# Two spectral layers with a residual: mode loads from another queue, a quarter of the chunks transposed on TensorE, and stores of the mixes in pairs

## The edit

Loads of y for all images but the first move from SyncE to ScalarE, in `pixels0` one group of channels at a time at steps 20, 22, 24 and 26 of an image's first half, in `pixels1` at step 9. In `pixels0` the fourth chunk of every four is no longer loaded transposed: TensorE transposes x into a bank of PSUM (`pt`) one step ahead, and VectorE copies it to `xo`. The mode sums (`sx`) lose their bank for that and use two banks of the inverse, later in the image. In the mixes two rounds are stored by one set of nine transfers. Some tables move to a pool that is freed earlier.

```diff
--- before.py
+++ after.py
@@ -401,14 +401,14 @@
         NG, CG = lay.NG, lay.CG
-        ys = t.sb("ys", [P, YS, 2, 4 * C])
+        ys = t.sb("ys", [P, 2, YS, 4 * C])
         sums, group_mm, bias_mm, root, step, centred, biased, staged, mixed, negative, folded, edged, zeroed = (t.sem(n) for n in names)
-        stored = t.sems("stored", YS)
+        stored = t.sems("stored", YS // 2)
@@ -418,12 +418,20 @@
-        def groups(row):
-            return row.rearrange("p (g n) -> p g n", g=NG)
-        def to(r, first, n):
-            return y_dram[:, r, :, first:first + n].rearrange("q g m c -> q g (m c)")
+        def groups(rows):
+            return rows.rearrange("p y (g n) -> p y g n", g=NG)
+        def to(rs, first, n):
+            return y_dram[:, rs.start:rs.stop, :, first:first + n].rearrange("q y g m c -> q y g (m c)")
+        def pair(r):
+            first = r - r % 2
+            return range(first, r + 1), slice(first % YS, first % YS + r % 2 + 1)
+        def leaves(r):
+            return r % 2 == 1 or r == R - 1
@@ -433,18 +441,20 @@
                 for r in range(R):
-                    y = r % YS
-                    sp.wait_ge(edged, 2 * (r + 1))
-                    if r == 0 and lay is L0:
-                        sp.wait_ge(biased, 2)
-                    for g in range(4):
-                        store(to(r, 4 * g, 4), groups(ys[32 * g + B:32 * g + ROW, y, 0]), y)
-                    store(to(r, 2 * S, 1), mode(yh[B:ROW, y], 0), y)
+                    if leaves(r):
+                        rs, ys_of = pair(r)
+                        y = r // 2 % 2
+                        sp.wait_ge(edged, 2 * (r + 1))
+                        if rs.start == 0 and lay is L0:
+                            sp.wait_ge(biased, 2)
+                        for g in range(4):
+                            store(to(rs, 4 * g, 4), groups(ys[32 * g + B:32 * g + ROW, 0, ys_of]), y)
+                        store(to(rs, 2 * S, 1), yh[B:ROW, ys_of].rearrange("p y (g m c) -> p y g m c", g=NG, m=4)[:, :, :, 0], y)
                         early[r](sp)
-                for y in range(YS):
-                    sp.wait_ge(stored[y], 16 * STORES * len(range(y, R, YS)))
+                for y in range(YS // 2):
+                    sp.wait_ge(stored[y], 16 * STORES * len(range(2 * y, R, YS)))
@@ -485,15 +495,17 @@
                     if r >= YS:
-                        act.wait_ge(stored[y], 16 * STORES * (r // YS))
+                        act.wait_ge(stored[r // 2 % 2], 16 * STORES * (r // YS))
                     act.wait_ge(negative, r + 1)
-                    nc.scalar.activation(mode(ys[0:ROW, y, 0], 0), mode(py[0:ROW, z, 0, 0:4 * C], 0), ACT.Copy).then_inc(edged, 1)
-                    nc.scalar.activation(mode(ys[0:ROW, y, 1], 0), mode(yh[0:ROW, y], 0), ACT.Copy, scale=-1.0).then_inc(edged, 1)
-                    act.wait_ge(edged, 2 * (r + 1))
-                    for g in range(4):
-                        act.dma_start(to(r, S + 4 * g, 4), groups(ys[32 * g:32 * g + RI * B, y, 1])).then_inc(stored[y], 16)
+                    nc.scalar.activation(mode(ys[0:ROW, 0, y], 0), mode(py[0:ROW, z, 0, 0:4 * C], 0), ACT.Copy).then_inc(edged, 1)
+                    nc.scalar.activation(mode(ys[0:ROW, 1, y], 0), mode(yh[0:ROW, y], 0), ACT.Copy, scale=-1.0).then_inc(edged, 1)
+                    if leaves(r):
+                        rs, ys_of = pair(r)
+                        act.wait_ge(edged, 2 * (r + 1))
+                        for g in range(4):
+                            act.dma_start(to(rs, S + 4 * g, 4), groups(ys[32 * g:32 * g + RI * B, 1, ys_of])).then_inc(stored[r // 2 % 2], 16)
@@ -539,8 +551,8 @@
                     dve.wait_ge(negative, r + 1)
-                    nc.vector.tensor_tensor(ys[:, y, 0], yh[:, y], py[:, z, 0, 0:4 * C], ALU.add)
-                    nc.vector.scalar_tensor_tensor(out=ys[:, y, 1], in0=yh[:, y], scalar=-1.0, in1=py[:, z, 0, 0:4 * C],
+                    nc.vector.tensor_tensor(ys[:, 0, y], yh[:, y], py[:, z, 0, 0:4 * C], ALU.add)
+                    nc.vector.scalar_tensor_tensor(out=ys[:, 1, y], in0=yh[:, y], scalar=-1.0, in1=py[:, z, 0, 0:4 * C],
@@ -725,11 +737,12 @@
     SUB = 4
+    FOURTH = 4
     TSLOTS, LAG = 8, 2
-    MODES_IN = {5: (0, 1), 6: (2, 3)}
@@ -739,26 +752,32 @@
         u = t.sb("u", [P, HALF, ROWS, C])
-        sx = t.ps("sx", [P, 512])
+        xo = t.sb("xo", [P, 2, BANK])
+        pt = t.ps("pt", [P, BANK])
         xt_loaded = t.sems("xt_loaded", TSLOTS)
-        names = ("pixels", "silu", "added", "summed", "t_copied", "squared", "reduced", "folded", "final", "u_loaded", "modes", "kept")
-        pixels, silu, added, summed, t_copied, squared, reduced, folded, final, u_loaded, modes, kept = (t.sem(n) for n in names)
+        names = ("pixels", "silu", "added", "summed", "t_copied", "squared", "reduced", "folded", "final", "u_loaded", "modes", "kept",
+                 "turned", "turned_copied")
+        (pixels, silu, added, summed, t_copied, squared, reduced, folded, final, u_loaded, modes, kept,
+         turned, turned_copied) = (t.sem(n) for n in names)
+        ROOM = PER - PER // FOURTH
-        APART, START = 6, (0, 7)
+        SPACING = ((0, 5), (7, 6))
         sums_at, high_at, low_at = [], [], []
-        for first in START:
+        for first, APART in SPACING:
             assert max(low_at[-1]) < STEPS
-        MODES_AT = {16 + 8 * n + i: (n, i) for n in range(2) for i in range(4)}
-        KEEP_AT = {20: 0, 28: 1}
+        Y_AT = {20 + 2 * g: g for g in range(lay.NG)}
+        MODES_AT = {22 + 4 * n + i: (n, i) for n in range(2) for i in range(4)}
+        KEEP_AT = {26: 0, 30: 1}
+        sx = [G.ps[:, n] for n in range(2)]
@@ -774,6 +793,17 @@
             return slice(a * BANK, (a + 1) * BANK)
+        def by_tensor(s):
+            return s % FOURTH == FOURTH - 1
+        def place(n):
+            return BLK * (n - n // FOURTH)
+        def turn_count(b, half, i):
+            return SB * (PER // FOURTH * b + UNIT // FOURTH * half + i // SB // FOURTH) + i % SB
@@ -781,16 +811,16 @@
-                def xt_load(b, n, a):
-                    m = BLK * n + a
-                    sp.dma_start(xt[:, m % TSLOTS], xt_dram[b, n, :, a]).then_inc(xt_loaded[m % TSLOTS], 16)
+                def xt_load(b, m):
+                    n = m // BLK + m // BLK // (FOURTH - 1)
+                    sp.dma_start(xt[:, m % TSLOTS], xt_dram[b, n, :, m % BLK]).then_inc(xt_loaded[m % TSLOTS], 16)
-                    v, m = divmod(BLK * (PER * b + n) + a + TSLOTS, BLK * PER)
-                    if v < B:
+                    v, m = divmod(BLK * ROOM * b + place(n) + a + TSLOTS, BLK * ROOM)
+                    if v < B and not by_tensor(n):
                         sp.wait_ge(pixels, J * (BLK * (PER * b + n) + a + 1))
-                        xt_load(v, m // BLK, m % BLK)
+                        xt_load(v, m)
@@ -825,15 +855,13 @@
                             load(v, ahead)
-                        if s in MODES_IN and new is not None:
-                            G.load(sp, new, MODES_IN[s])
                 for m in range(TSLOTS):
-                    xt_load(0, m // BLK, m % BLK)
+                    xt_load(0, m)
@@ -858,13 +886,22 @@
+                def turn(b, half, i):
+                    n, (a, j) = UNIT * half + i // SB, divmod(i % SB, J)
+                    if i % SB == 0:
+                        pe.wait_ge(loaded[n % SLOTS], 16 * (PER // SLOTS) * b + 16 * (n // SLOTS) + 16)
+                    count = turn_count(b, half, i)
+                    if not is_first(count):
+                        pe.wait_ge(turned_copied, count)
+                    for c in range(4):
+                        tr = nc.tensor.transpose(pt[:, c * P:(c + 1) * P], x[:, n % SLOTS, j, a * BANK + c * P:a * BANK + (c + 1) * P], k["ident"][:])
+                    tr.then_inc(turned, 1)
                         pe.wait_ge(u_loaded, 32 * (v + 1))
-                        if not (is_first(v) and n == 0):
-                            pe.wait_ge(kept, 2 * v + n)
                     xis = range(KN // 2 * n + 2 * i, KN // 2 * n + 2 * i + 2)
-                    mm = modes_of(nc, sx[:, 2 * i * L1.KYR:], u, tab, L1, xis, i == 0, i == 3)
+                    mm = modes_of(nc, sx[n][:, 2 * i * L1.KYR:], u, tab, L1, xis, i == 0, i == 3)
@@ -874,20 +911,32 @@
                         step = SB * PER * b + STEPS * half + i
-                        if j == 0:
-                            m = BLK * (UNIT * half + s) + a
-                            pe.wait_ge(xt_loaded[m % TSLOTS], 16 * (BLK * PER // TSLOTS) * b + 16 * (m // TSLOTS) + 16)
+                        if by_tensor(s):
+                            here = xo[:, i % 2]
+                        else:
+                            m = place(UNIT * half + s) + a
+                            here = xt[:, m % TSLOTS, j]
+                            if j == 0:
```

(31 more changed lines are left out.)

## The computation

```python
def _L0_conv_ref(X, W_res, b_res, fw0, fw1):
    res = X @ W_res + b_res
    X_ft = rfft2(X)                          # only 32 x 16 modes are used
    out_ft[:, :, :16, :16] = einsum('bixy,ioxy->boxy', X_ft[:, :, :16, :16], w0)
    out_ft[:, :, -16:, :16] = einsum('bixy,ioxy->boxy', X_ft[:, :, -16:, :16], w1)
    return silu(irfft2(out_ft) + res)

def _L1_conv_ref(X, kernel_re, kernel_im):   # the same with 32 x 17 modes, no res, no silu
    ...

x = x + _L0_conv_ref(_gn(x), ...)
x = x + _L1_conv_ref(_gn(x), ...)
```

## Where the time went without the edit

| | |
|---|---|
| median of 3 runs | 2649.6 us (2645.67 to 2650.14) |
| the profiled execution: its own time, its span | 2654.47 us, 2652.7 us |
| TensorE, VectorE, ScalarE, GpSimd busy over the span | 2185.3, 1445.8, 1132.7, 899.9 us |
| moved by DMA | 892.00 MB, mean 336 GB/s |
| TensorE busy from 660 to 1650 us (inside `pixels0`) | 887 of 990 us |
| start of `pixels1` (first piece of the chain) | 1895.4 us |
| granted TensorE clock | 0.9 to 1.0 in most of `forward0` and `pixels0`, 0.50 in `pixels1` |

### Profiler output for the unedited kernel

How to read it: one execution, slowest core, us unless ns; L and a number is a source line. 1 busy time by engine, 2 the same in 40 slices (tenths; PEclk the granted TensorE clock), 3 DMA queues, 4 the chain that set the end, 5 groups by cost and what they waited for, 6 DMA issues and landing times. The chain is left out here.

```text
span 2652.7 us, 55515 instructions
## 1 busy us (share of the span) xinstructions
PE 2185.3 (82%) x22630; PEld 1436.0 (54%) x22630; DVE 1445.8 (55%) x1213; ACT 1132.7 (43%) x1697; POOL 899.9 (34%) x388
## 2 busy tenths in 40 slices
PE   6999997368989989998898889975399778877977
PEld 1665566256666767767676666754244323432432
DVE  5887784245646656565565647553245345334434
ACT  6787682155646556564564646551111100100110
POOL 5786681025544445454454545450000000000000
PEclk8999997579999999999999999986555555555555
DMA  9998895368989989898998989985688988988987
GB/s 398 347 360 309 302 359 235 76 224 338 391 307 378 374 315 398 341 372 317 373 392 294 396 341 383 396 335 202 239 342 377 388 332 338 424 331 335 402 355 334
DMA packets 186199, 892.00 MB, mean 336 GB/s; under 512 B 34222, under 2 KB 57552, under 8 KB 101360
## 3 DMA queue, kind: packets, MB, share of 16 engines
q1 hardware_dynamic: 177312, 886.13, 85.3%
q10 hardware_dynamic: 8656, 2.57, 0.4%
HBM read 598.41 MB, written 290.20 MB: 335 GB/s over the span
## 5 line engine op out<-in xcount | busy, mean ns | idle before, releaser
L951 POOL TENSOR_TENSOR b_x<-b_x,b_sl 128x1024 f32<-128x1024 f32 x256 | 603.0, 2367 | 764.1 <-DMA b_x<-in_x 415.7
L970 DVE TENSOR_REDUCE b_part<-b_q 128x64 f32<-128x1024 f32 x256 | 498.7, 1959 | 147.1 <-ACT b_q L911 142.7
L884 PEld LDWEIGHTS b_z<-k_wscaled,b_xt 128*128 128x128 f32 x4096 | 563.2, 199 | 23.0
L884 PE MATMUL b_z<-k_wscaled,b_xt 128*128 (+1 forms) x4096 | 564.4, 283 | 0.0
L1180 DVE TENSOR_TENSOR x_x<-x_x,p_z 128x1024 f32<-128x1024 f32 x256 | 312.6, 1221 | 427.5 <-PE p_z L1104 427.5
L934 ACT ACTIVATE b_sl<-b_z 128x512 f32<-128x512 f32 x512 | 303.2, 595 | 436.9 <-PE b_z L884 376.4
L1104 PE MATMUL p_z<-p_g,k_inv_h 33*128 33x512 f32 x1024 | 460.8, 1079 | 1.2 <-ACT p_g L1085 1.2
L680 DVE SCALAR_TENSOR_TENSOR b_g<-b_g,k_signs,b_pg 34x512 fp32r<-34x512 f32 x256 | 188.8, 750 | 346.4 <-ACT b_g L675 343.4
L1085 ACT ACTIVATE p_g<-p_pg 128x512 f32<-128x512 f32 x128 | 76.0, 597 | 628.0 <-PE p_pg L1077 544.5
L703 PE MATMUL b_z<-b_g,k_inv_h 98*128 98x512 f32 x512 | 257.6, 503 | 98.8 <-ACT b_sl L934 78.1
L333 POOL TENSOR_TENSOR a_red<-a_red,a_q 128x1024 f32<-128x1024 f32 x120 | 288.4, 2404 | 46.0 <-ACT a_q L295 36.9
(11 more groups left out here) (72 smaller groups left out, 1343.4 us busy)
## 6 DMA issues: line engine op xcount, KB each, us to landing
w_arena<-in_x SPq DMA_DIRECT2D x128, 1024.0 KB, 6.0
b_xt<-in_xt SPq DMA_DIRECT2D x256, 512.0 KB, 12.1
b_x<-in_x SPq DMA_DIRECT2D x128, 1024.0 KB, 12.0
x<-b_x SPq DMA_DIRECT2D x128, 1024.0 KB, 13.9
x_x<-x SPq DMA_DIRECT2D x128, 1024.0 KB, 22.0
out<-x_x SPq DMA_DIRECT2D x128, 1024.0 KB, 24.1
m_w<-in_w SPq DMA_DIRECT2D x17, 1024.0 KB, 6.4
t<-b_ts SPq DMA_DIRECT2D x256, 66.0 KB
```

Source lines behind the costliest of these rows:

```text
L884: mm = nc.tensor.matmul(z[:, i % 2, c * P:(c + 1) * P], xt[:, m % TSLOTS, j, c * P:(c + 1) * P], k["wscaled"][:, b], start=False, stop=Tru ...
L951: nc.gpsimd.tensor_tensor(here, here, sl[:, J * a:J * (a + 1)], ALU.add).then_inc(added, 1)
L970: nc.vector.tensor_reduce(part[:, BLK * (s % SUB) + a], q[:, a].rearrange("p j (w c) -> p c (j w)", c=C), AX.X, ALU.add).then_inc(reduced, 1)
```

## Timing with the edit

Run time went up by 6.8%.

The changed kernel takes 2829.2 us (median), against 2649.9 us of the kernel before in the same measurement: ratio 1.0677, 95% interval 1.0656 to 1.0699. It is 179 us slower, where 2555 us was forecast.

A forecast was written before the change was run, and what follows sets the result against it. The prediction took the second pixel pass to be bound by a loop through SyncE's queue; gains of 55 us there, 30 in the mixes and 10 in the first pass took 2650 to 2555 us, range 2480 to 2635.

The forecast's parts named there:

- 10 us of gain: First pixel pass: a quarter of the transposed loads goes, about 100 us of transfer, against 512 transposes on TensorE; 10 us gained.
- the price of a turned chunk: First pixel pass: turning counted as 512 TensorE transposes, about 71 us at 138 ns each, with TensorE already 90% busy.
- The rival sentence of the forecast: First pixel pass: late x, then transpose, copy, matmul in series, 6 us for each of 32 chunks; near 2755 us; slower 0.10.
- the gains of the other stages: Second pixel pass and mixes: 85 us gained, which the slower case set against its 190 us lost.
- the 71 us forecast for the transposes: First pixel pass: TensorE gets 512 transposes, about 71 us at the 138 ns one matmul occupies.
- That x would come late: First pixel pass: GpSimd waits 360.2 us for x, which turned chunks need before the matmul, an estimated 6 us earlier.
- a gain of 55 us forecast: Second pixel pass: seven of eight mode loads issued from ScalarE, about 14 steps early, remove most of their wait; 55 us gained.
- queueing delay behind 1 MB transfers: Second pixel pass: SyncE issues mode loads behind store waits, then they queue; about 200 us for eight, some 27 us each.
- 30 us forecast: Both mixes: half as many issues from ScalarE give about 12 us in the first and 18 us in the second.
- ScalarE's issue time for the limit of a round: First mix: ScalarE spends 36.0 us issuing, 2.25 us in each of 16 rounds, while TensorE idles 23.8 us; about 12 us gained.
- its 18 us for the second mix: Second mix: half as many issues should give 18 us, part of the 30 us for both mixes.

## Afterwards

### Why the prediction was wrong

**Main cause: the turned chunks, about 103 of the 179 us, through the copy on VectorE.** Most of the rest, about 72 us, goes with the moved loads of the modes: 2829.2 us with them, 2757.3 with the loads back on SyncE. In the first pixel pass the forecast set 33.5 MB less of loads against 71 us more of TensorE work and expected 10 us of gain. The pass became 120 us longer. With these loads back, and the transposing of chunks (turning) on or off, the kernel took 2757.3 or 2654.3 us. With all transposes but without VectorE's copies and the waits for them, the pass took 1225.1 us instead of 1319.7 (one execution); with no turning 1218.8. So the step that failed is the price of a turned chunk: it was counted as work of TensorE, and the copy on VectorE, a new link between every transpose and its matmul, had no term in the sum. The rival sentence of the forecast named that chain ("transpose, copy and matmul in series"), for 190 us, and gave it too little chance: 0.10 for any slower outcome. Even that rival kept the gains of the other stages, and so ended at 2755 us where 2829.2 was measured.

The timeline of the changed kernel inside one turned chunk shows how 0.69 us of copy becomes a wait (start, duration, engine, line, operation, and in brackets the idle time before with what ended it):

```profile
1051.06 0.69 DVE L1056 COPY b_xo<-b_pt 128x512 f32<-128x512 f32 x1 [0.69 <-PE b_pt L897]
...
1051.90 0.60 PE L897 MATMUL b_pt<-k_ident,b_x 128*128 128x128 f32 x4
...
1052.59 0.58 ACT L687 ACTIVATE b_g<-b_pg 64x512 fp32r<-64x512 f32 x1
...
1053.20 0.75 DVE L692 SCALAR_TENSOR_TENSOR b_g<-b_g,k_signs,b_pg 34x512 fp32r<-34x512 f32 x1 [1.46 <-ACT b_g L687]
...
1053.98 1.93 DVE L1022 TENSOR_REDUCE b_part<-b_q 128x64 f32<-128x1024 f32 x1
...
1055.94 0.69 DVE L1056 COPY b_xo<-b_pt 128x512 f32<-128x512 f32 x1
...
1056.69 0.66 PE L897 MATMUL b_pt<-k_ident,b_x 128*128 128x128 f32 x4 [3.06 <-DVE b_xo L1056]
...
1058.57 1.06 PE L897 MATMUL b_pt<-k_ident,b_x 128*128 128x128 f32 x4
1058.82 0.60 ACT L984 ACTIVATE b_sl<-b_z 128x512 f32<-128x512 f32 x1 [3.05 <-PE b_z L929]
```

L1056 is the copy, L897 the transposes, L692 a step of the inverse transform and L1022 a reduction, both on VectorE, and L984 the silu. The transposes were done at 1052.50, but in VectorE's program order the copy stands behind L692, which waits for ScalarE, and behind a reduction of 1.93 us, so it starts at 1055.94. TensorE cannot go on, since there is one bank to transpose into; ScalarE's silu then waits for TensorE, and VectorE's next L692 and reduction wait for ScalarE. VectorE was busy 59% of this pass before and looked free; its order was not. A second bank for the transposes, or another place for the copy in VectorE's order, was not tried. The Trainium skill ("TensorE: Matmul & The Clock Gate", Part 4: PE-mode transpose) says that a transpose on TensorE lands in PSUM and so needs a copy after it. The trace agrees: 128 copies of 691 ns, in a place where each can hold up several engines.

Part of the cost is TensorE's clock. In the rows above it has waited 3.06 us before the transposes at 1056.69, and the next four take 1.06 us instead of 0.66: the granted clock was 1.00 from 1045 to 1056.6 us and 0.85 from 1056.6 to 1068 us, that is, for some of the time at the lower of its two levels (1.2 instead of 2.4 GHz). Over the pass, with the loads back on SyncE, the same 9811 matmuls kept TensorE busy for 1161.78 us at a mean clock of 0.93 with the copies, and for 1122.98 us at 0.96 without them (those of the turned chunks on zeros), so some 39 of the 94.6 us show as slower matmuls. That TensorE's busy time grew by 75 us, close to the 71 us forecast for the transposes, is therefore chance: without the copies it grew by 31.5 us over no turning.

**That x would come late** for the transposes was part of the forecast's argument. TensorE's transposes waited 20 us for x in all; it was a side matter. With the copies left out they waited 101.8 us for x, and the pass still took only 1225.1 us.

**The second pass: a gain of 55 us forecast, 56 us lost.** The forecast read the wait of some 27 us for the modes (y) in the chain as a queueing delay behind 1 MB transfers, to be removed by another queue. (TensorE itself stood idle 146.3 us for the eight loads, 18 us each.) The step that failed is that the move was free: the sum had no term for what loads on a second queue do to the 1 MB transfers. With the loads moved to ScalarE and nothing else changed, the second pass took 804.4 us instead of 756.8. The kernel before with y loaded only once took 74.8 us an image, 651.9 us for the pass (one execution). With y loads that nobody waits for, issued by SyncE, an image took about 94 us (one execution), just what the kernel before takes with its waits. So the waiting was not what cost time; the loads themselves were. Rates in 40 equal slices of a stretch of the second pass, first the kernel before (2130 to 2240 us):

```profile
GB/s 429 429 426 352 45 27 27 27 92 265 386 398 421 376 430 429 429 423 429 426 429 426 420 423 426 426 423 429 426 426 429 423 426 429 429 426 423 414 66 27
```

y loaded once (2200 to 2300 us):

```profile
GB/s 429 423 426 429 433 426 423 426 429 423 436 423 426 426 423 429 429 433 426 423 426 429 423 436 426 426 426 423 429 429 433 426 423 426 426 426 436 423 426 426
```

y loads on SyncE that nobody waits for (2200 to 2300 us):

```profile
GB/s 429 433 419 429 423 426 433 426 429 423 423 426 433 426 433 419 429 423 213 33 26 26 29 69 261 305 414 410 417 356 430 439 429 416 426 426 423 429 439 419
```

the changed kernel (2420 to 2530 us):

```profile
GB/s 301 331 408 429 244 267 318 352 355 197 361 316 173 306 313 140 276 369 185 283 405 420 313 167 384 429 414 235 277 429 426 334 250 414 429 363 250 405 423 390
```

All 16 DMA engines together move about 427 GB/s here, one of them a sixteenth, 27 GB/s. While y passes, the rate is 26 to 33 GB/s for some 12 us: by these figures one engine works and fifteen stand idle. SyncE meanwhile hands out nothing new; in the kernel before it issued (start, duration):

```profile
2131.24 0.32 SPq L1025 DMA_DIRECT2D x_x<-x  x1
2131.61 0.50 SPq L1135 DMA_DIRECT2D out<-x_x  x1
2132.15 16.29 SPq L1053 DMA_DIRECT2D p_y<-y  x4
2148.49 4.32 SPq L1025 DMA_DIRECT2D x_x<-x  x1
```

The four loads of y hold it for 16.29 us, where the issue of a 1 MB transfer ahead of them takes 0.32 or 0.50 us. All 32 issues of y in this pass took it 102.3 us, close to the 104.9 us by which the pass is longer than with y loaded once. What makes such an issue long, the one busy engine or something else, is not shown. In the packet records of the kernel before, the 68 packets of y of one image (4224 bytes each) follow one another, most of them 160 ns apart, and at most two overlap. On ScalarE's queue issuing is quick in this pass (28 issues in 7.7 us), but the same 68 packets are 466 ns apart: the engine alternates one of them (164 ns) with one 8 KB packet (309 ns), for 30 to 34 us. Then the queue does not run dry at once, but that engine's share of every 1 MB transfer is late, SyncE waits for whole transfers, and the other engines run dry in turn: 140 to 429 GB/s, and stores that land in 29.6 instead of 24.1 us. An image takes 101 to 105 us once this has set in (the first three took 84), 94 with y on SyncE's queue, 75 with no y. The late share of one engine is read from the packets; engines are not named in the records, so that last link is inferred. It is not the whole account either: 68 packets of 164 ns are 11 us of one engine, and the image grows by 26 or more; and the last image, in which no y is loaded, still takes 115.1 us from its first add to the end of the run, against 93.6 with y loaded once. Why this sets in only at the fourth image, and why it outlasts the loads, is open.

The Trainium skill ("DMA: Bandwidth & Descriptors", Why a DMA increments its semaphore by 16 and not by 1) says that a transfer is split over the largest number of engines up to 16 that divides the slowest dimension of both sides. These loads have 17 rows, which by that rule means one engine; the trace agrees, at 26 to 33 GB/s. No load with another row count was tried in this pass. The same page (Issuing engines are not separate DMA queues) says that transfers from another issuing engine share the same 16 engines and interleave; the trace agrees, with packets of the two queues in turn, 466 ns from one of y to the next.

**The mixes: 30 us forecast, none found.** With turning off and the loads back, what is left of the change gives 1.0004 of the time; the stretches with the two mixes were 1.6 and 2.6 us shorter, which is within the spread of the runs. The forecast took ScalarE's issue time for the limit of a round, because TensorE was idle beside it; that is the step that failed here, and its 18 us for the second mix had no row behind them. With the issues halved ScalarE waits for TensorE's matmuls instead (35.1 us), and TensorE's idle time rose from 23.8 to 26.8 us. A round took 3.9 us, against 4.0 before. It goes by a loop of matmuls, ScalarE's copy and VectorE's folds and scalings; that this loop is the limit is read from the trace and was not tested.

**The loads on ScalarE in the first pass** cost some 14 to 17 us net: 153 us of standing still while issuing, nearly all of it given back in the second halves of the images, where SyncE is freed (about 75 to 61 us each).

### What to carry to other kernels

A new stage in a pipeline is priced by its place in the program order of each engine that it touches, not by its busy time: a 0.69 us copy behind a reduction that waits for others cost some 3 us a turned chunk, 94.6 us in all. A DMA wait at the end of a chain may stand for bandwidth that a badly shaped transfer takes from all others: look at the rate slice by slice, and where it drops to a sixteenth, look at the transfer's shape before its queue (another shape was not tried here). And an engine's issue time beside another's idle time is no limit until a loop through both has been followed.

### What the runs showed of the hardware that was not expected

280 KB of y an image, loaded in pieces of 17 rows, took about 12 us at 26 to 33 GB/s where 427 GB/s was moved without them, and stretched an image from 74.8 to 94 us on the busy queue, and to 101 to 105 us on a second queue. SyncE stood for 102.3 us in the 32 issues of these loads. Dropping 33.4 MB of loads brought no time in the first pass even without the copies: 1225.1 us, against 1218.8 with all loads and no turning, while the DMA share was 0.88 instead of 0.92. And waits of some 3 us ahead of TensorE's work cost twice: the wait itself, and matmuls at the lower clock after it (the same 9811 in 1161.78 instead of 1122.98 us).
